# Front of a fused four-layer kernel: k, q, v projection order in tile 0, order of GpSimd's memsets, half of the first value copies on GpSimd, and seven unread products on TensorE

## The chip, the cores and the metric

One core of one Trainium2 chip runs the whole program. The metric is device time in microseconds (us) from one launch, lower is better. PE is TensorE, DVE is VectorE, ACT is ScalarE, POOL is GpSimd, SP is the queue that issues the transfers.

## The reference, cut to what matters

x has shape (2, 2048, 128). Four layers follow one another:

1. Causal linear attention with 16 heads of 8 columns: `phi_q = elu(x Wq^T)+1`, `phi_k = elu(x Wk^T)+1`, `V = x Wv^T`. Over chunks of 128 tokens, `A = (q k^T) * tril`, `num = A V + q S`, `den = rowsum(A) + q z + eps`, `out = num/den`, and then `S += k^T V`, `z += sum k`. The result goes through `Wo`, and the residual and a layer norm follow.
2. A linear layer on int8: x scaled by its global maximum, rounded, multiplied with int8 weights and scaled back; residual and norm.
3. A gated recurrence over time (`c = f c + i z`) with a norm inside; residual and norm.
4. A mixture of 8 experts (top 2) with a shared expert, computed for all experts; residual and norm.

The change touches only the start of layer 1, and computes the same values.

## The kernel before, in words

The 4096 tokens are 8 tiles of 512, a tile is 4 chunks of 128. Each engine has its own program, written out by hand in the order in which it issues; they meet at semaphores. The attention phase (0 to about 185 us) does, per tile, a front of projections and, per chunk, scores, masking, the products with the values and with the running state, the division and the projection with `Wo`. From 185 us on the other three layers run interleaved, tile by tile.

The start, engine by engine, with the names and lines that matter:

- **SP** loads x's tile 0, then Wq, Wk, Wv, Wo, small vectors, x's tile 1 and the large weights.
- **PE** waits for POOL's constants and for the four weights, turns them (`weights_turned`, a transpose each, helper line L1558), turns x (`x_transposed`), projects v into bank 6 (L1598, plain f32 products, two instructions each), q into bank 5 and k into bank 4 (`product3`, L1562, L1563, L1566: high by high, high by low, low by high), turns k back to token order (`k_transposed`), spreads three rows over the partitions (`rows_spread`, L1578), and begins chunk 0: `score` (L1633), `key_values` (L1644), tile 1's x, `from_state` (L1650), `attend` (L1675), `from_first_half`. Then come `project_v(1)`, `score(1)`, `key_values(1)` and `project_q(1)`, and the next chunk.
- **ACT** copies the turned weights and x out of PSUM (L454, L471, L473), copies v to `v_tok` (L481), takes exp of q and k (L488, L493), and copies the values of the 16 heads of a tile into the block layout `v_own` that `attend` reads: `own_values(t, p, b)`, four copies (L515) for each b in 0 to 3. b of 0 and 1 feed the first half of `attend`, b of 2 and 3 the second. `front_ktok` copies the turned keys.
- **DVE** splits weights and x into high and low parts (L1046, L1048, L1221), makes the causal mask's spans (L1095), and makes q and k: `min(exp, 1)` (L1066, L1076) and `max(x, 0) + that` (L1071, L1081). `first_heads` makes k's head blocks 0 and 1 (L1088).
- **POOL** writes the constants, sets `v_tok` to ones, cuts the causal mask, zeroes the state, zeroes `k_first` and `v_own` for both buffers (`attention_zeros(0)` and `(1)`, L824, L825, L828), makes k's head blocks 2 and 3 (`split_heads`, L855), and then makes the low part of x's tile 1 (`x_low(1)`, L820), without which PE may not start `project_q(1)`.

`score` of tile 0 waits until all four head blocks are there:

```python
if n == 0:
    pe.wait_ge(s["kheads_p"], 4 * (t + 1))
    pe.wait_ge(s["q_ready"], t + 1)
```

## Time and profile before

| | |
|---|---|
| median of 3 runs | 542.87 us (542.49 to 543.17) |
| the profiled execution | 542.71 us, of which the span of its instructions is 541.0 us |
| PE busy | 492.3 us (91%), 4293 matmuls |
| PE weight load | 396.5 us (73%) |
| DVE busy | 400.4 us (74%) |
| ACT busy | 323.8 us (60%) |
| POOL busy | 304.4 us (56%) |
| mean granted clock of PE | 0.977 of full speed |

Busy time is the sum over an engine's instructions. The granted clock is 1.00 at 2.4 GHz and 0.50 at 1.2 GHz. The profile also tells, for each wait, which instruction of which engine released it. Times below count from the first instruction of the span.

### The profile page before, as it was taken

How to read it: one execution, taken by the hardware profiler on the slowest of the kernel's cores; microseconds unless marked ns; L12 is line 12 of the kernel's file. 1: busy time of each engine (PE TensorE's matmuls, PEld its weight loads, DVE VectorE, ACT ScalarE, POOL GpSimd, SP SyncE). 2: the span in 40 equal slices, each digit the busy share in tenths (PEclk: the TensorE clock that was granted, in tenths of full speed). 3: DMA queues.
4: the chain of work that ended last, by engine and by line, in shares of the span. 5: the costliest groups of instructions: out<-in, count | busy, mean ns of one | idle time of the engine just before them, and what ended most of it. 6: DMA issues, size and time to landing. Idle time of an engine off the chain costs nothing. (4 is left out here: it accounts for less than half of the span.)

```text
span 541.0 us, 12686 instructions
## 1 busy us (share of the span) xinstructions
PE 492.3 (91%) x4293; PEld 396.5 (73%) x4293; DVE 400.4 (74%) x1110; ACT 323.8 (60%) x712; POOL 304.4 (56%) x411
## 2 busy tenths in 40 slices
PE   4899999999999697879999999999999999999994
PEld 3788888888887565666777777777777777777783
DVE  3376587686696776867877977977977886878685
ACT  4564765765763334357667667658658657666653
POOL 8444464463463214166576576676676676557563
PEclk9699999999999889989999999999999999999998
DMA  5610000000000000000000000000000000000001
GB/s 146 152 34 1 22 22 3 22 22 3 2 4 2 1 1 2 1 1 0 2 0 3 19 1 1 21 1 2 19 2 1 21 0 2 21 1 1 21 0 40
DMA packets 15078, 8.37 MB, mean 15 GB/s; under 512 B 1603, under 2 KB 15014, under 8 KB 15014
## 3 DMA queue, kind: packets, MB, share of 16 engines
q1 hardware_dynamic: 15014, 7.56, 5.3%
q8 instruction: 34, 0.56, 0.4%
q14 instruction: 30, 0.25, 0.2%
HBM read 5.46 MB, written 2.10 MB: 14 GB/s over the span
## 5 line engine op out<-in xcount | busy, mean ns | idle before, releaser
L993 POOL TENSOR_TENSOR hid_lo<-hid,hid_hi 128x512 fp32r<-128x512 f32 (+1 forms) x111 | 143.6, 1295 | 99.0 <-ACT hid_hi L699 94.9
L1440 DVE TENSOR_TENSOR gu<-bank0to,w_bc 128x512 f32<-128x512 f32 x88 | 60.7, 689 | 32.9 <-PE bank0to L1566 31.2
L1562 PE MATMUL bank0to<-x3T_hi,w_hi 128*128 128x512 f32 (+1 forms) x192 | 79.0, 411 | 0.0
L1566 PE MATMUL bank0to<-x3T_lo,w_hi 128*128 128x512 f32 (+1 forms) x192 | 76.3, 398 | 0.0
L1563 PE MATMUL bank0to<-x3T_hi,w_lo 128*128 128x512 f32 (+1 forms) x192 | 76.2, 397 | 0.0
L699 ACT ACTIVATE hid_hi<-hid 128x512 fp32r<-128x512 f32 (+1 forms) x112 | 69.9, 624 | 7.4 <-DVE hid L1448 6.1
L1102 DVE TENSOR_TENSOR scores<-bank0to,causal_half 128x768 f32<-128x768 f32 x32 | 30.6, 957 | 45.9 <-PE bank0to L1633 45.7
L1444 DVE TENSOR_TENSOR hid<-gu,bank0to 128x512 f32<-128x512 f32 x64 | 44.0, 688 | 20.4 <-ACT bank0to L688 18.7
L688 ACT ACTIVATE bank0to<-bank0to 128x512 f32<-128x512 f32 x64 | 37.6, 587 | 30.1 <-PE bank0to L1566 30.0
L1562 PE MATMUL bank<-hid_hi,w_hi 128*128 128x512 f32 (+1 forms) x112 | 45.0, 402 | 0.0
L1566 PE MATMUL bank<-hid_lo,w_hi 128*128 128x512 f32 (+1 forms) x112 | 44.4, 397 | 0.1
L1563 PE MATMUL bank<-hid_hi,w_lo 128*128 128x512 f32 (+1 forms) x112 | 44.5, 397 | 0.0
L1566 PEld LDWEIGHTS bank0to<-x3T_lo,w_hi 128*128 128x128 f32 (+1 forms) x192 | 36.1, 188 | 9.2 <-DVE x3T_lo L1370 0.3
L515 ACT ACTIVATE v_own<-v_tok 32x128 f32<-32x128 f32 x128 | 40.5, 316 | 3.0
L1563 PEld LDWEIGHTS bank0to<-x3T_hi,w_lo 128*128 128x128 f32 (+1 forms) x192 | 36.2, 189 | 7.4
L1562 PEld LDWEIGHTS bank0to<-x3T_hi,w_hi 128*128 128x128 f32 (+1 forms) x192 | 36.1, 188 | 7.3
L1633 PE MATMUL bank0to<-qT,k_heads 32*128 32x64 f32 (+1 forms) x1024 | 36.2, 277 | 0.0
L1633 PEld LDWEIGHTS bank0to<-qT,k_heads 32*128 32x128 f32 x1024 | 32.6, 190 | 4.4 <-issue 1.3
L952 POOL TENSOR_TENSOR rstd<-var_eps,minus_half 128x4 f32<-128x4 f32 x27 | 30.4, 1127 | 4.0
L1675 PE MATMUL bank<-scores,v_own 128*36 128x64 f32 (+1 forms) x1024 | 30.0, 213 | 0.0
L1675 PEld LDWEIGHTS bank<-scores,v_own 128*36 128x36 f32 x1024 | 26.4, 117 | 4.7 <-issue 0.3
L863 POOL TENSOR_SCALAR a_var<-a_mv 128x4 f32<-128x4 f32 x7 | 1.4, 195 | 46.7 <-DVE a_mv L1156 46.7
(240 smaller groups left out, 1187.0 us busy)
## 6 DMA issues: line engine op xcount, KB each, us to landing
x_cur<-in_L_attn_x_dram SPq DMA_DIRECT2D x8, 256.0 KB, 2.8
out_dram<-x SPq DMA_DIRECT2D x7, 256.0 KB, 2.3
w_ff<-in_L_ffn_W_dram SPq DMA_DIRECT2D x2, 704.0 KB, 5.8
w_ff<-in_L_ffn_W_dram SPq DMA_DIRECT2D x8, 88.0 KB, 5.2
w_ff<-in_L_ffn_Ws_dram SPq DMA_DIRECT2D x2, 176.0 KB, 6.1
w_nat<-in_L_attn_W_dram SPq DMA_DIRECT2D x1, 256.0 KB, 3.5
out_dram<-x SPq DMA_DIRECT2D x2, 128.0 KB, 1.8
w_raw<-in_L_ffn_weight_int_dram SPq DMA_DIRECT2D x1, 128.0 KB, 4.3
```

Source lines behind the costliest of these rows:

```text
L515: nc.scalar.activation(v_own[p][32 * r:32 * r + 32, :, QUADS * b:QUADS * (b + 1), r, 0:D], v_tok[p][32 * b:32 * b + 32, :, r::4, 0:D], ACT ...
L688: nc.scalar.activation(ps_g[j % 3][:], ps_g[j % 3][:], ACT.Silu).then_inc(s["silu_ready"], 1)
L699: nc.scalar.activation(hid_hi[b][0:m], hid[b][0:m], ACT.Copy).then_inc(s["hi_ready"], 1)
L993: nc.gpsimd.tensor_tensor(hid_lo[b][0:m], hid[b][0:m], hid_hi[b][0:m].bitcast(F32), ALU.subtract)\
L1102: nc.vector.tensor_tensor(scores[:], ps_scores, causal_half[:].unsqueeze(1).to_broadcast([P, QUADS, SCORES]), ALU.mult).then_inc(s["masked ...
L1440: nc.vector.tensor_tensor(gu[j % 2][:], ps_u[j % 2][:], w_bc[p][:], ALU.mult)\
L1444: nc.vector.tensor_tensor(hid[b][:], gu[j % 2][:], ps_g[j % 3][:], ALU.mult)\
L1562: nc.tensor.matmul(o, w1, x_hi, start=first, stop=False)
L1563: nc.tensor.matmul(o, w0, x_hi, start=False, stop=False)
L1566: return nc.tensor.matmul(o, w1, x_lo, start=False, stop=last)
L1633: ins = nc.tensor.matmul(ps_scores[:, g, at:at + span], k_heads[p][rows, 4 * n + b, :, :].rearrange("p r j -> p (r j)"), qT[p][rows, end - ...
L1675: ins = nc.tensor.matmul(ps_numT[rows, end - size:end], v_own[p][:, n, QUADS * b + g, :, :].rearrange("p r d -> p (r d)"), scores[:, g, at ...
```

## The change

In tile 0, PE projects k first, then q, then v. `project_k(0)` now waits for the high part of x and the split weights alone, and for x's low part only ahead of its third product. `rows_spread` stands behind the first `score`. PE multiplies the identity by itself into bank 3, which nobody reads before `score` overwrites it: five times ahead of `weights_turned` and twice behind `x_transposed(0)` (`keep_warm`). ACT and DVE follow the new order; DVE makes head block 0 ahead of q and block 1 behind it. POOL runs `attention_zeros(0)` first of its longer memsets, runs `attention_zeros(1)` only behind `split_heads(0)`, and between these makes the eight copies of `own_values` with b of 2 and 3 of tile 0, which ACT no longer makes. `attend` of chunk 0 waits for ACT's 8 copies in its first half and for POOL's 8 in its second; later counts are 8 lower. The semaphore `one_set` is folded into `z_set`.

```diff
...
@@ -476,7 +476,9 @@
                 act.wait_ge(s["v_ps"], t + 1)
                 if t > 1:
                     act.wait_ge(s["kv_ps"], SUB * (t - 1))
-                    act.wait_ge(s["vown_ready"], 16 * (t - 1))
+                    act.wait_ge(s["vown_ready"], 16 * (t - 1) - 8)
+                    if t == 2:
+                        act.wait_ge(s["vown_pool"], 8)
                 act.wait_ge(s["v_ones"], 2)
                 nc.scalar.activation(v_tok[p][:].rearrange("p s h d -> p (s h) d")[:, :, 0:D],
                                      bank_v(t)[:].rearrange("p (n d) -> p n d", d=D), ACT.Copy)\
@@ -564,14 +566,12 @@
 
             weights_out(0)
             front_x(0)
+            front_k(0)
+            front_q(0)
             front_v(0, 0)
-            front_q(0)
-            front_k(0)
             for b in range(2):
                 own_values(0, 0, b)
             front_ktok(0, 0)
-            for b in range(2, 4):
-                own_values(0, 0, b)
             rows_out()
             front_x(1)
             for i in range(PAIRS):
@@ -790,29 +790,21 @@
...
             nc.gpsimd.memset(minus_half[:], -0.5).then_inc(s["consts_ready"], 1)
             pool.wait_ge(s["consts_ready"], 1)
             nc.gpsimd.memset(w_ff[96:P, W_COLS - P:W_COLS], 0.0).then_inc(s["ff_pad_zero"], 1)
             pool.wait_ge(s["ff_pad_zero"], 1)
-            for p in range(2):
-                nc.gpsimd.memset(v_tok[p][:], 1.0).then_inc(s["v_ones"], 1)
-
-            for r in range(4):
-                part = causal[32 * r:32 * r + 32, :]
-                nc.gpsimd.affine_select(out=part, in_=part, compare_op=ALU.is_ge, fill=0.0, base=0,
-                                        pattern=[[1, HALF]], channel_multiplier=-1).then_inc(s["span_set"], 1)
-                pool.wait_ge(s["span_set"], r + 1)
             def x_low(t):
                 pool.wait_ge(s["xThi_ready"], t + 1)
                 pool.wait_ge(s["k_ps"], t)
@@ -828,15 +820,21 @@
                     nc.gpsimd.memset(v_own[p][32 * r:32 * r + 32, :, :, r, D:DV], 1.0).then_inc(s["vown_set"], 1)
                     pool.wait_ge(s["vown_set"], 5 * p + 2 + r)
 
+            attention_zeros(0)
+            for p in range(2):
+                nc.gpsimd.memset(v_tok[p][:], 1.0).then_inc(s["v_ones"], 1)
+
+            for r in range(4):
+                part = causal[32 * r:32 * r + 32, :]
+                nc.gpsimd.affine_select(out=part, in_=part, compare_op=ALU.is_ge, fill=0.0, base=0,
+                                        pattern=[[1, HALF]], channel_multiplier=-1).then_inc(s["span_set"], 1)
+                pool.wait_ge(s["span_set"], r + 1)
             nc.gpsimd.memset(state[:], 0.0).then_inc(s["state_zero"], 1)
             nc.gpsimd.memset(carry[:], 0.0).then_inc(s["state_zero"], 1)
             nc.gpsimd.memset(keep[:], 1.0).then_inc(s["state_zero"], 1)
             nc.gpsimd.memset(kv_own[:], 0.0).then_inc(s["state_zero"], 1)
             pool.wait_ge(s["state_zero"], 4)
             nc.gpsimd.memset(keep[:, TPB // 2 - 1:TPB // 2], 0.0).then_inc(s["state_zero"], 1)
-            attention_zeros(0)
-            attention_zeros(1)
-
             def keep_residual(t, p):
                 pool.wait_ge(s["x_loaded"], 16 * (t + 1))
                 if not (isinstance(t, int) and t == 0):
@@ -893,6 +891,17 @@
 
             pool.wait_ge(s["quad_ready"], 1)
             split_heads(0, 0)
+            pool.wait_ge(s["v_ready"], 1)
+            pool.wait_ge(s["vown_set"], 5)
+            pool.wait_ge(s["kheads_p"], 4)
+            for b in (2, 3):
+                for r in range(4):
+                    if b > 2 or r:
+                        pool.wait_ge(s["vown_pool"], 4 * b + r - 8)
+                    nc.gpsimd.tensor_copy(v_own[0][32 * r:32 * r + 32, :, QUADS * b:QUADS * (b + 1), r, 0:D],
+                                          v_tok[0][32 * b:32 * b + 32, :, r::4, 0:D]).then_inc(s["vown_pool"], 1)
+            pool.wait_ge(s["vown_pool"], 8)
+            attention_zeros(1)
             x_low(1)
             pool.wait_ge(s["rows_bc_ready"], 1)
             keep_residual(0, 0)
@@ -1081,10 +1090,10 @@
                 nc.vector.scalar_tensor_tensor(kT[p][:], bank_k(t)[:], 0.0, exp_k[:], ALU.max, ALU.add)\
                   .then_inc(s["k_ready"], 1)
 
-            def first_heads():
+            def first_heads(part):
 
                 dve.wait_ge(s["k_ready"], 1)
-                for r in range(2):
+                for r in (part,):
                     nc.vector.tensor_scalar(k_heads[0][:, :, r, :], kT[0][:].rearrange("p (q j) -> p q j", j=32),
                                             in_quad[:, r:r + 1], None, ALU.mult).then_inc(s["kheads_p"], 1)
 
@@ -1221,9 +1230,10 @@
             nc.vector.tensor_tensor(xT_lo[:], xT[:], xT_hi[:].bitcast(F32), ALU.subtract).then_inc(s["xTlo_ready"], 1)
             dve.wait_ge(s["quad_ready"], 1)
             causal_spans()
+            front_k(0, 0)
+            first_heads(0)
             front_q(0, 0)
-            front_k(0, 0)
-            first_heads()
+            first_heads(1)
             parameters()
             mask(0)
             keep_values(0)
@@ -1604,13 +1614,16 @@
                 if t:
                     pe.wait_ge(s["v_ready"], t + 1)
                 pe.wait_ge(s["xTlo_ready"], t + 1)
-                pe.wait_ge(s["wT_split"], 1)
                 product3(ps_proj[:], wT_hi[:, 0, :], wT_lo[:, 0, :], xT_hi[:], xT_lo[:], True, True).then_inc(s["q_ps"], 1)
 
             def project_k(t):
                 if t:
                     pe.wait_ge(s["q_ready"], t + 1)
-                product3(bank_k(t)[:], wT_hi[:, 1, :], wT_lo[:, 1, :], xT_hi[:], xT_lo[:], True, True).then_inc(s["k_ps"], 1)
+                else:
+                    pe.wait_ge(s["xThi_ready"], 1)
+                    pe.wait_ge(s["wT_split"], 1)
+                product3(bank_k(t)[:], wT_hi[:, 1, :], wT_lo[:, 1, :], xT_hi[:], xT_lo[:], True, True,
+                         None if t else ("xTlo_ready", 1)).then_inc(s["k_ps"], 1)
 
             def k_transposed(t, p):
                 pe.wait_ge(s["q_ready"], t + 1)
@@ -1665,8 +1678,10 @@
                 sums_times_q(kv_own[:, 0], n, p, HALF, False, True).then_inc(s["state_used"], 1)
 
             def attend(c, n, p, t, h):
-                if n == 0:
-                    pe.wait_ge(s["vown_ready"], 16 * t + 8 * (h + 1))
+                if n == 0 and t == 0:
+                    pe.wait_ge(s[("vown_ready", "vown_pool")[h]], 8)
+                elif n == 0:
+                    pe.wait_ge(s["vown_ready"], 16 * t + 8 * h)
                 pe.wait_ge(s["masked"], c + 1)
                 for b, at, size in spans(h):
                     for g in range(QUADS):
@@ -1729,17 +1744,24 @@
                     if c == NC - 2:
                         w8_turned()
 
+            def keep_warm(n):
+
+                for _ in range(n):
+                    nc.tensor.matmul(pb[3][:, 0:P], ident[:], ident[:], start=True, stop=True)
+
             pe.wait_ge(s["consts_ready"], 1)
+            keep_warm(5)
             weights_turned(0)
             x_transposed(0, 0)
+            keep_warm(2)
             pe.wait_ge(s["w_tr_copied"], 1)
+            project_k(0)
+            project_q(0)
             project_v(0)
-            project_q(0)
-            project_k(0)
             k_transposed(0, 0)
-            rows_spread()
             pe.wait_ge(s["state_zero"], 5)
             score(0, 0, 0, 0)
+            rows_spread()
             key_values(0, 0, 0, 0)
             x_transposed(1, 1)
             for i in range(PAIRS):
```

**PE's order at the start** (bank4 holds k, bank5 q, bank6 v of tile 0). Before:

```order
L1558 MATMUL bank0to3<-ident,w_nat 128x128 x4
L1558 MATMUL bank5<-ident,x_cur0 128x128 x4
L1598 MATMUL bank6<-wT,xT 128x128 x4
L1562 MATMUL bank5<-xT_hi,wT_hi 128x512
L1563 MATMUL bank5<-xT_hi,wT_lo 128x512
L1566 MATMUL bank5<-xT_lo,wT_hi 128x512
L1562 MATMUL bank4<-xT_hi,wT_hi 128x512
L1563 MATMUL bank4<-xT_hi,wT_lo 128x512
L1566 MATMUL bank4<-xT_lo,wT_hi 128x512
L1558 MATMUL bank5<-ident,kT0 128x128 x4
L1578 MATMUL bank7<-rows,ones_row 128x384
L1633 MATMUL bank0to3<-qT0,k_heads0 128x64 x4
```

Now:

```order
L1750 MATMUL bank0to3<-ident 128x128 x5
L1568 MATMUL bank0to3<-ident,w_nat 128x128 x4
L1568 MATMUL bank5<-ident,x_cur0 128x128 x4
L1750 MATMUL bank0to3<-ident 128x128 x2
L1572 MATMUL bank4<-xT_hi,wT_hi 128x512
L1573 MATMUL bank4<-xT_hi,wT_lo 128x512
L1576 MATMUL bank4<-xT_lo,wT_hi 128x512
L1572 MATMUL bank5<-xT_hi,wT_hi 128x512
L1573 MATMUL bank5<-xT_hi,wT_lo 128x512
L1576 MATMUL bank5<-xT_lo,wT_hi 128x512
L1608 MATMUL bank6<-wT,xT 128x128 x4
L1568 MATMUL bank5<-ident,kT0 128x128 x4
```

Two groups of unread products are new, v has gone from first to last of the projections, and nothing is left between the turned keys and the scores: the three rows (L1588 now) follow the scores.

**POOL's order ahead of the low part of x's tile 1** (`k_first0` and `v_own0` are tile 0's buffers, the ones with 1 are tile 1's). Before:

```order
L824 MEMSET k_first0 128x512
L825 MEMSET v_own0 128x2304
L828 MEMSET v_own0 32x64 x4
L824 MEMSET k_first1 128x512
L825 MEMSET v_own1 128x2304
L828 MEMSET v_own1 32x64 x4
L855 TENSOR_SCALAR k_heads0<-kT0,in_quad 128x16x32 x2
L820 TENSOR_TENSOR xT_lo<-xT,xT_hi 128x512
```

Now:

```order
L853 TENSOR_SCALAR k_heads0<-kT0,in_quad 128x16x32 x2
L901 COPY v_own0<-v_tok0 32x4x4x8 x8
L816 MEMSET k_first1 128x512
L817 MEMSET v_own1 128x2304
L820 MEMSET v_own1 32x64 x4
L812 TENSOR_TENSOR xT_lo<-xT,xT_hi 128x512
```

The first three rows of before have gone to the front, right behind the constants. Tile 1's zeros and the eight copies now lie between the head blocks of tile 0 and the low part of x's tile 1.

## Rows read from the trace of the kernel before

**Rows 1.** Stretches of the span: length, PE busy, granted clock, DMA share, GB/s.
```profile
15.00:24.70 9.70, 9.61 (x87) 0.50 0.76 145
```

**Rows 2.** A stretch, all engines busy in turn, then clock, DMA, GB/s.
```profile
25.00:178.00 153.00, 147.97 (x2617) 130.26 (x2617) 109.78 (x334) 90.40 (x247) 73.66 (x124) 1.00 0.05 13
```

**Rows 3.** Timeline of PE, start of the span: start, length, instructions, idle before and releaser.
```profile
5.10 1.08 PE L1558 MATMUL bank0to<-ident,w_nat 128*128 128x128 f32 x4 [5.10 <-DMA w_nat<-in_L_attn_Wo_dram]
...
7.82 2.05 PE L1598 MATMUL bank<-wT,xT 128*128 128x128 f32 x8 [0.78 <-ACT xT L471]
...
15.09 1.08 PE L1558 MATMUL bank<-ident,kT 128*128 128x128 f32 x4 [3.13 <-DVE kT L1081]
16.10 1.64 PE L1578 MATMUL bank<-rows,ones_row 1*128 1x384 f32 x2
16.97 2.32 PE L1633 MATMUL bank0to<-qT,k_heads 32*128 32x64 f32 x32
...
22.19 1.55 PE L1675 MATMUL bank<-scores,v_own 128*36 128x64 f32 x32
```

**Rows 4.** Timeline of ACT, start of the span.
```profile
12.00 0.60 ACT L493 ACTIVATE exp_k<-bank 128x512 f32<-128x512 f32 x1 [0.22 <-PE bank L1566]
12.49 2.69 ACT L515 ACTIVATE v_own<-v_tok 32x128 f32<-32x128 f32 x8
```

**Rows 5.** Timeline of DVE, start of the span.
```profile
2.62 0.18 DVE L1041 TENSOR_REDUCE in_quad<-head_of 128x4 f32<-128x16 f32 x1 [2.62 <-POOL minus_half L804]
...
8.20 0.69 DVE L1221 TENSOR_TENSOR xT_lo<-xT,xT_hi 128x512 fp32r<-128x512 f32 x1
8.80 0.78 DVE L1095 COPY causal_half<-causal 128x64 f32<-128x64 f32 x4
11.88 1.27 DVE L1066 TENSOR_SCALAR exp_q<-exp_q 128x512 f32<-128x512 f32 x1 [2.31 <-ACT exp_q L488]
...
13.80 0.42 DVE L1076 TENSOR_SCALAR exp_k<-exp_k 128x512 f32<-128x512 f32 x1
14.25 0.69 DVE L1081 SCALAR_TENSOR_TENSOR kT<-bank,exp_k 128x512 f32<-128x512 f32 x1
14.98 1.33 DVE L1088 TENSOR_SCALAR k_heads<-kT,in_quad 128x512 f32<-128x512 f32 x2
```

**Rows 6.** Timeline of POOL, start of the span.
```profile
6.51 0.52 POOL L824 MEMSET k_first<- 128x512 f32 x1
...
10.38 0.53 POOL L824 MEMSET k_first<- 128x512 f32 x1
10.85 2.03 POOL L825 MEMSET v_own<- 128x2304 f32 x1
...
15.23 1.64 POOL L855 TENSOR_SCALAR k_heads<-kT,in_quad 128x512 f32<-128x512 f32 x2 [0.86 <-DVE kT L1081]
22.70 1.26 POOL L820 TENSOR_TENSOR xT_lo<-xT,xT_hi 128x512 fp32r<-128x512 f32 x1 [5.84 <-ACT xT_hi L473]
...
26.10 0.61 POOL L881 CAST w_hi<-w_ff 128x176 fp32r<-128x176 f32 x2
```

**Rows 7.** Timeline of PE, once its clock is full.
```profile
27.22 0.48 PE L1562 MATMUL bank<-xT_hi,wT_hi 128*128 128x512 f32 x1
...
28.70 0.92 PE L1675 MATMUL bank<-scores,v_own 128*36 128x64 f32 x32
...
36.71 0.60 PE L1558 MATMUL bank<-ident,kT 128*128 128x128 f32 x4
...
43.16 0.92 PE L1675 MATMUL bank<-scores,v_own 128*36 128x64 f32 x32
...
45.52 1.09 PE L1633 MATMUL bank0to<-qT,k_heads 32*128 32x64 f32 x32
...
47.26 0.49 PE L1562 MATMUL bank<-xT_hi,wT_hi 128*128 128x512 f32 x1
```

**Rows 8.** A stretch after the attention: length, PE busy, granted clock, DMA.
```profile
233.00:237.00 4.00, 4.00 (x15) 0.57 0.02 4
```

18 lines of the change are left out of this document (9 added, 9 removed).

## The prediction

> **What bounds the kernel now.** I read the stretches of the span first. From 25 to 178 us PE is busy for 148.0 of 153 us at a granted clock of 1.00, and no other engine comes near [rows 2]. The attention phase is PE's own work at full clock, so whatever PE is ahead of time when it enters, it keeps; behind it come layers with other waits, but none of them waits for something that comes at a fixed time. The change can therefore be read at one point, the start of chunk 1's `attend`, at 28.70 now [rows 7].
>
> Ahead of that point PE does not work at its rate. PE's timeline shows four things [rows 3]: it waits for the last of the four weights until 5.10; it pauses for 3.13 us ahead of the turned keys, released by DVE's `kT`; its first scores start at 16.97; and its work there is slow. The scores take 2.32 us, later the same 32 take 1.09 [rows 7]. The stretch from 15.0 to 24.7 has PE busy for 9.61 of 9.70 us at a clock of 0.50, that is 1.2 GHz [rows 1]. Before this stretch lies the pause, and the work is the same as in later chunks.
>
> What makes the pause? DVE's and ACT's timelines tell. ACT takes exp of k at 12.00, the last of its row [rows 4]; DVE first makes q, and q's minimum, which takes 0.42 us for k, takes 1.27 us [rows 5]. POOL is then inside the memset of 10.85, 2.03 us long [rows 6]. `kT` ends at 14.94, DVE's head blocks at 16.31, POOL's head blocks, which start at 15.23 and take 1.64, at 16.87 [rows 5, 6], and the scores follow 0.1 later.
>
> **The change, step by step.** *Five unread products.* They may start when the constants are there, 2.6 [rows 5]. A product is two instructions, and eight took 2.05 us [rows 3], so ten take 2.6 and end at 5.2, against the weights at 5.10. Bounds: they cost nothing, or 0.3 if the first is slow in starting. I take 0. *Two more* need 1.0 us behind x's transposes (7.0), and end at 8.0, ahead of 8.2, when x's high part is there (DVE's L1221 waits for it [rows 5]). Cost 0. Whether any of the seven also brings the full clock earlier I count at nothing.
>
> *k first.* Two products at 8.2, the third behind x's low part at 8.89 [rows 5]; one takes 0.49 at full clock [rows 7], 0.65 at half, so k is there at 9.5 and its exp (0.60 [rows 4]) at 10.1. DVE's mask spans must wait for POOL: `attention_zeros(0)`, from 6.51 to 10.38, 3.87 us [rows 6], now stands ahead of the causal cuts, which so end at 9.0. The spans take 0.78 [rows 5] and end at 9.8, just ahead of exp. POOL's list up to the heads is as long as before without tile 1's zeros, so it is through at 10.4. k's minimum (0.42, or up to 0.3 held) ends at 10.5 to 10.8, `kT` (0.69) at 11.4. Before it was 14.94.
>
> *q behind it.* Head block 0 takes 0.67 (half of 1.33 [rows 5]), to 12.1. Now q's minimum meets POOL's two head blocks, 11.5 to 13.1: 0.42 if it gets in between them, up to 0.85 more if it does not (1.27 less 0.42 [rows 5]). `qT` ends at 13.2 to 14.0, head block 1 at 13.9 to 14.7. I take 14.1 for the first score, 2.9 us earlier than 16.97. The GPSIMD Engine Reference of the Trainium skill (Key points) says that GpSimd shares its SBUF interfaces with VectorE and contends with instructions in a 2-port mode; the 1.27 of this trace agrees, and if that hit both minima in full the forecast's saving would be 3.0 us.
>
> *The clock.* PE's pause now lies between the end of v and `qT`. q ends at 10 to 10.9, v (2.05 at half, half of that at full) at 11.0 to 12.2, the turned keys start at 13.2 to 14.0: a pause of 1.0 to 3.0, likeliest 1.7, against 3.13. I take it that the clock stays at full. The turned keys took 1.08 at half and take 0.60 at full [rows 3, 7]. TensorE: Matmul & The Clock Gate of the Trainium skill (Part 4: PE-mode transpose) says that the full clock does not engage for transposes; these two rows differ, and the measurement decides. By the page three groups of four would keep their slow length, and the saving would shrink by 1.4 us.
>
> *To the first `attend`.* The scores end at 15.2, the three rows (0.9 at half, from 16.10 to 16.97 [rows 3]) take 0.5. The next wait is for the turned keys' copies on ACT, which stand behind eight value copies: v is copied at 12.5, the eight take 2.69 [rows 4], two more of 0.6 bring it to 16.3. From there to `attend` the same work took about 3.0 at half, so 1.5: 17.8, instead of 22.19, 4.4 earlier. ACT's other eight copies are gone; nothing on ACT waits for that.
>
> *POOL's eight copies.* The trace of before has no such copy. From below: a cast of 128x176 takes 0.31, two in 0.61 [rows 6], and ACT's own copy is 0.34 [rows 4]; from above: a head block of 128x512, four times the elements, takes 0.82 [rows 6]. I take 0.31, the nearest in size. From 14.1, behind head block 1, they end at 16.6; the second half of `attend` needs them at 18.2. Cover 1.6. At 0.82 they end at 20.7, and `attend` loses 2.5.
>
> *What is late next: x's low part of tile 1.* It stands behind POOL's copies and tile 1's zeros now. 16.6 + 3.9 + 1.26 [rows 6] = 21.8. PE asks for it 4.1 us behind `attend` (43.16 to 47.26 [rows 7], with two small items too many), at 21.9. Nothing is left of its cover. From `project_q(1)` to the next `attend` are 1.5 us (27.22 to 28.70 [rows 7]): 23.4, so 5.3 us ahead. With the late ends (first score at 14.7, copies at 0.4, POOL slowed by DVE as much as DVE by POOL, 0.5) it is 3.9 to 4.0 ahead. I take 4.7. Later counts of the waits are the same waits; costed at nothing.
>
> **Sum.** 542.71 of the profiled execution less 4.7 is 538.0; the median is 0.16 above that execution, so the forecast is **538.2 us**, own range 537.2 to 539.2. 0.2% is 1.1 us, about what a measurement can tell from no change.
>
> **The rivals.** *The clock falls all the same.* If q's minimum is held and v is early, the pause is near 3 us, what it was. Then the scores take 2.3 from 14.1, the rows 0.9, the rest 3.0 to `attend` at 20.3, and chunk 0 another 6.5 as now (22.19 to 28.70): 26.8, 1.9 ahead; 1.3 to 3.0 with the late ends and with a clock that rises sooner. Time 541.0, range 539.8 to 541.5. For it: the pause is only 0.1 to 2 us shorter. Chance 0.25.
>
> *The moved schedule also loses a slow stretch later.* Between 233 and 237 the mean clock is 0.57 with PE busy throughout [rows 8], so 3.4 us ran at half, 1.7 us lost, behind another pause. Everything there now comes some 5 us earlier, and where the clock falls may change. Without that stretch 536.5; range 535.5 to 537.2. It can also go the other way, which is inside the ranges above. Chance 0.15.
>
> *The lead is not kept.* Against it is [rows 2]; for it only that a transfer or POOL's weight splitting might not come forward. 542.8. Chance 0.04.
>
> *Slower, by POOL's copies.* They read and write runs of 8 numbers on 32 partitions, for which no row exists. `attend` of chunk 1 comes at 14.1 + 8p + 3.9 + 1.26 + 1.5, so it is where it was at p = 1.0 us a copy, and each 0.1 above costs 0.8: at 1.2 us, 544.5. Against it: a head block with four times the elements takes 0.82 [rows 6]. Chance 0.03.
>
> The forecast keeps 0.53. The range for 8 in 10 leaves out the outer part of the second rival and the last ones: 536.0 to 541.0. Faster by over 0.2%: 0.53 + 0.15 + 0.25, less 0.01, 0.92; within 0.2%: 0.05; slower: 0.03.
>
> **What would show it.** Right: `kT` at 11.4, first score near 14.1 at about 1.1 us for the 32, a granted clock of 1.00 from 12 to 25, POOL's copies near 0.31, `attend` at 17.8 and 23.4 to 24.8. Wrong: a clock of 0.50 behind 14, a wait of PE for POOL's `v_own` or `xT_lo` beyond 1 us, weights turned later than 5.4, or a lead at chunk 1 that isn't there at 178.

## The result and the profile after

The changed kernel takes **541.14 us** (median of 6 runs, 540.17 to 542.61) against 542.94 for the kernel before on the same chip: ratio 0.997, 95% interval 0.9958 to 0.9982, so 1.8 us less. Forecast were 538.2, with a range of 536.0 to 541.0; the time is 0.14 above its upper end. The profiled execution took 542.61, the slowest of the six. Its span, 540.8, is 0.2 below that of the kernel before, and this is the first thing to keep in mind: the spans of the six executions of this one kernel go from 538.3 to 540.8, and the trace shows the longest.

PE's timeline from the start of the span (it answers to [rows 3] and to the first of [rows 7]):

```profile
2.66 2.50 PE L1750 MATMUL bank0to<-ident 128*128 128x128 f32 x10 [2.66 <-POOL minus_half L804]
5.00 1.11 PE L1568 MATMUL bank0to<-ident,w_nat 128*128 128x128 f32 x4
...
8.77 0.48 PE L1572 MATMUL bank<-xT_hi,wT_hi 128*128 128x512 f32 x1 [1.22 <-DVE wT_lo L1057]
...
10.36 1.05 PE L1608 MATMUL bank<-wT,xT 128*128 128x128 f32 x8
13.92 1.11 PE L1568 MATMUL bank<-ident,kT 128*128 128x128 f32 x4 [2.51 <-DVE qT L1080]
14.96 1.93 PE L1646 MATMUL bank0to<-qT,k_heads 32*128 32x64 f32 x32
16.69 1.62 PE L1588 MATMUL bank<-rows,ones_row 1*128 1x384 f32 x2
18.24 0.85 PE L1657 MATMUL bank<-v_tok,k_first 128*128 128x144 f32 x2
...
21.21 1.55 PE L1690 MATMUL bank<-scores,v_own 128*36 128x64 f32 x32
...
27.84 0.92 PE L1690 MATMUL bank<-scores,v_own 128*36 128x64 f32 x32
```

The unread products end where the weights arrive, and the products for k, q and v run at the full pace (v takes 1.05, in [rows 3] 2.05). Then PE pauses for 2.51 us, and behind the pause everything is slow again: the clock's records have 0.50 from 13.95 to 24.19. The stretch from 14 to 25 (columns as in [rows 2]) has PE busy throughout:

```profile
14.00:25.00 11.00, 11.00 (x100) 9.12 (x102) 2.44 (x6) 3.84 (x10) 9.17 (x21) 0.54 0.83 168
```

The first score is 2.0 us earlier than before, `attend` of chunk 0 1.0 (21.21 for 22.19), `attend` of chunk 1 0.86 (27.84 for 28.70).

The timelines of DVE and of POOL at the same place (for [rows 5, 6]):

```profile
6.79 1.11 DVE L1055 CAST wT_hi<-wT 128x512 fp32r<-128x512 f32 x1 [3.97 <-ACT wT L454]
7.93 0.69 DVE L1057 TENSOR_TENSOR wT_lo<-wT,wT_hi 128x512 fp32r<-128x512 f32 x1
...
9.78 1.31 DVE L1104 COPY causal_half<-causal 128x64 f32<-128x64 f32 x4 [0.51 <-POOL causal L829]
...
11.59 0.69 DVE L1090 SCALAR_TENSOR_TENSOR kT<-bank,exp_k 128x512 f32<-128x512 f32 x1
...
12.72 0.42 DVE L1075 TENSOR_SCALAR exp_q<-exp_q 128x512 f32<-128x512 f32 x1
13.17 0.69 DVE L1080 SCALAR_TENSOR_TENSOR qT<-bank,exp_q 128x512 f32<-128x512 f32 x1
13.78 0.80 DVE L1097 TENSOR_SCALAR k_heads<-kT,in_quad 128x512 f32<-128x512 f32 x1
```

```profile
6.51 1.11 POOL L825 MEMSET v_tok<- 128x576 f32 x2
7.55 2.12 POOL L829 TENSOR_SCALAR_AFFINE_SELECT causal<-causal 32x64 f32<-32x64 f32 x4
...
14.74 2.78 POOL L901 COPY v_own<-v_tok 32x128 f32<-32x128 f32 x8 [0.45 <-DVE k_heads L1097]
```

DVE's cast of the weights lies beside POOL's memset of `v_tok` and takes 1.11. So k's product starts at 8.77, not at 8.2. POOL's causal cuts take 2.12 beside DVE's work (1.15 in the kernel before, where DVE was idle), DVE waits 0.51 for them, and `kT` ends at 12.28. q's minimum is not held at all (0.42). POOL's copies take 0.35 each.

The last instruction of layer 1's phase that I followed, DVE's `amax` at 189.9 before, is 0.91 ahead, the first tile's end at 270.9 is 0.94 ahead, the last one's 0.22.

### The profile page after: what moved, and what is told of

It reads as the page before. It is cut to its first block and busy times, and to the rows that moved or that the text cites. A ratio compares the mean times of both kernels' runs of the same rounds, so it can differ in the third digit from the quotient of the medians.

```text
span 540.8 us, 12707 instructions
## 1 busy us (share of the span) xinstructions
PE 493.9 (91%) x4307; PEld 397.6 (74%) x4307; DVE 400.6 (74%) x1110; ACT 321.4 (59%) x704; POOL 307.8 (57%) x419
## 5 line engine op out<-in xcount | busy, mean ns | idle before, releaser
L517 ACT ACTIVATE v_own<-v_tok 32x128 f32<-32x128 f32 x120 | 38.0, 317 | 2.9
L853 POOL TENSOR_SCALAR k_heads<-kT,in_quad 128x512 f32<-128x512 f32 x30 | 20.8, 714 | 12.6 <-DVE kT L1090 11.4
```

The costliest lines, as they stand in the source:

```text
L517: nc.scalar.activation(v_own[p][32 * r:32 * r + 32, :, QUADS * b:QUADS * (b + 1), r, 0:D], v_tok[p][32 * b:32 * b + 32, :, r::4, 0:D], ACT ...
```

## The experiments

Each was compared with the kernel before on its chip, and the chips differ (the kernel before has 542.6 to 543.7 on them), so runs are held against one another by their ratios. A ratio is not the quotient of the two medians; the two can differ by up to 0.002. "Lead" is how much earlier an instruction comes than in the trace of the kernel before. The kernels are the changed kernel with the edit shown, unless told otherwise.

**1. The change, unedited**, for a second trace and a second median.

> The changed kernel once more, unedited. Theory A (the clock falls in PE's pause of 2.5 us between v and the turned keys, and stays at half for about 10 us): the same pause and the same fall, at a moment that may differ by some us from 13.95; where it falls later or not at all, the run is shorter by up to 3 us. Median near 541.1, single runs 540 to 542.6. Theory B (the lead is lost to holds between DVE and POOL, the clock matters little): the runs differ by under 0.5 us whatever the clock does.

541.31 us (9 runs), ratio 0.997, interval 0.9954 to 0.9986. The trace falls to half clock at 14.02 and has `attend` of chunk 1 at 27.84 again. The nine spans go from 536.6 to 540.9; as theory A has it, the four longest (540.7 to 540.9) have the lowest mean clocks (0.974 to 0.978), the other five 0.980 to 0.983. This trace is again one of the long ones.

**2. The pause filled**: nine more unread products between v and the turned keys.

```diff
             project_v(0)
+            keep_warm(9)
             k_transposed(0, 0)
```

> Nine more unread products in PE's pause between v and the turned keys, about 2.2 us. Theory A: the clock stays at 1.00 from k's products on, the 32 first scores take 1.1 instead of 1.9 us, the first attend starts at 18.2 instead of 21.2, chunk 1's at about 24 instead of 27.8, and the time is 537.5 (536.8 to 538.5). Theory B: the first scores start no earlier, attend of chunk 1 within 0.5 us of 27.8, time 541.

540.91 us (6 runs), ratio 0.9953, interval 0.9939 to 0.9968. PE's timeline:

```profile
14.66 1.09 PE L1646 MATMUL bank0to<-qT,k_heads 32*128 32x64 f32 x32
...
203.63 1.12 PE L1568 MATMUL bank<-ident,x 128*128 128x128 f32 x4 [1.74 <-ACT x L587]
204.40 3.22 PE L1783 MATMUL bank0to<-w_hi,wT_hi 128*128 128x512 f32 x8
```

The start is what the clock theory says: full pace through it, `attend` at 17.92 and 24.16, a lead of 4.5 that is still 4.38 at `amax`. The time is not: 540.9 for 537.5, and only 0.4 below run 1's on the same chip, with intervals that overlap. (Three of the six executions also took 2.6 to 3.0 us outside of the span of instructions, the others 1.9 to 2.0. Why is open.) In this trace the clock falls at 203, behind another pause of 1.74 us, where the trace of before has none. The lead is 2.95 at 271 and 2.34 at the end. PE also waits 0.69 for POOL's low part of x's second tile, ahead of chunk 1.

**3. Without the seven unread products.**

```diff
-            keep_warm(5)
...
-            keep_warm(2)
```

> The changed kernel without its seven unread products, the rest as it is. Theory A: k's and q's products run at half clock, each 0.43 instead of 0.23 us apart, k is there 0.2 to 0.8 later, v ends near 12.4 and PE's pause shrinks to under 2 us; time 541.0 to 542.0, at most 0.8 slower than with them. If the unread products were what the change gains by: 542.9, the time of the kernel before.

542.07 us (12 runs), ratio 0.9971, interval 0.9953 to 0.9989: by the ratio as good as the change, by the median 0.8 behind run 1 on the same chip. Now k's, q's and v's products run at half pace until 13.3, so v is late, the pause shrinks to 0.60, and turned keys (0.66) and scores (1.09, from 14.68) are at full pace; the clock falls at 16.55, behind PE's wait of 1.39 for ACT's `k_first`. `attend` of chunk 1 is at 27.25. In these traces the unread products make the projections quick and the pause long.

**4. The rows in the pause**: `rows_spread` behind v instead of behind the first score.

```diff
             project_v(0)
+            rows_spread()
             k_transposed(0, 0)
             pe.wait_ge(s["state_zero"], 5)
             score(0, 0, 0, 0)
-            rows_spread()
```

> The product that spreads the three rows moved from behind the first scores into PE's pause behind v. It took 1.55 us at half clock between the scores and key_values (16.69 to 18.24). If it lies on the path: key_values starts at 16.7 and the time is 539.6 (1.5 less), more if the product also keeps the clock up. If key_values waits for ACT's copies of the turned keys anyway: those ended at 16.1 in the changed kernel, so at most 0 to 0.3 less would be gained, 541.

541.65 us (5 runs), ratio 0.9968, interval 0.9956 to 0.998. `key_values` starts at 16.67 instead of 18.24, `attend` is at 19.64 and 25.52, a lead of 3.18 until `amax`. The rows themselves are 1.57 of the 2.3 that it is ahead of the change's trace; the rest comes from a half-clock stretch of 6.8 us (14.10 to 20.93) instead of 10.2. The lead is 1.63 at 271, again with a fall, at 205.25. By the ratio nothing is gained on the change.

**5. POOL's causal cuts ahead of the ones in `v_tok`.**

```diff
             attention_zeros(0)
-            for p in range(2):
-                nc.gpsimd.memset(v_tok[p][:], 1.0).then_inc(s["v_ones"], 1)
-
             for r in range(4):
...
                 pool.wait_ge(s["span_set"], r + 1)
+            for p in range(2):
+                nc.gpsimd.memset(v_tok[p][:], 1.0).then_inc(s["v_ones"], 1)
```

> The changed kernel with POOL's causal cuts ahead of its v_tok memsets. In the changed kernel the cast of the weights on DVE took 1.11 us beside the v_tok memsets (0.46 before), and DVE then waited 0.5 us for the causal cuts. If these holds are on the path: k's products start at 8.2 instead of 8.8, kT is there near 11.2 instead of 12.3, the first score starts near 13.9 instead of 15.0. With a clock that falls all the same the time is 540.2 (0.9 less than the changed kernel), with one that stays up 537. If the holds are covered by something else: 541.1.

542.11 us (12 runs), ratio 0.9992, interval 0.9982 to 1.0003. DVE's timeline, then POOL's:

```profile
6.95 0.43 DVE L1055 CAST wT_hi<-wT 128x512 fp32r<-128x512 f32 x1 [4.14 <-ACT wT L454]
...
8.90 1.88 DVE L1104 COPY causal_half<-causal 128x64 f32<-128x64 f32 x4
```

```profile
6.50 1.71 POOL L826 TENSOR_SCALAR_AFFINE_SELECT causal<-causal 32x64 f32<-32x64 f32 x4
8.27 1.11 POOL L830 MEMSET v_tok<- 128x576 f32 x2
```

The cast has its 0.43 back. The spans now lie beside the memset and take 1.88, still `kT` is there 0.31 earlier and the first score at 14.37 instead of 14.96; the other 0.3 is the clock, which falls at 14.76, behind the turned keys (0.66 for 1.11). The trace leads by 2.6 until `amax`. Then it loses 1.5 at a fall at 205.91 and 0.6 at 282 and 350, and ends 0.58 ahead. The median is no better than the change's: eleven of the twelve spans lie between 539.8 and 540.6, with mean clocks of 0.976 to 0.978, so in time this order of POOL isn't shown to help.

**6. ACT makes all 16 copies**, POOL none.

```diff
             front_ktok(0, 0)
+            for b in range(2, 4):
+                own_values(0, 0, b)
             rows_out()
...
             split_heads(0, 0)
-            pool.wait_ge(s["v_ready"], 1)
...
             attention_zeros(1)
```

> The changed kernel with all sixteen value copies on ACT again. Theory A (PE's half clock sets the start of attend, 21.2): ACT's last eight copies end at 18.9, ahead of it, and nothing moves: 541.1, within 0.4. If POOL's copies carry part of the gain: 542 or more.

544.08 us (12 runs), ratio 1.0027, interval 1.0014 to 1.0041: 3 us slower than the change. Theory A is out; "542 or more" is met, but not for the reason given there. The trace is of the fastest of the twelve (541.25), and shows it all the same. DVE's timeline, then POOL's:

```profile
13.75 3.22 DVE L1087 TENSOR_SCALAR k_heads<-kT,in_quad 128x512 f32<-128x512 f32 x1
```

```profile
14.67 2.02 POOL L817 MEMSET v_own<- 128x2304 f32 x1
```

With nothing between, POOL's zeros of tile 1 run beside DVE's head block 1, which takes 3.22 us instead of 0.80. The first scores start at 17.07. In the change, POOL's wait for that head block and its copies hold these memsets back. The GPSIMD Engine Reference of the Trainium skill (Key points) has the shared SBUF interfaces of the two engines; these rows agree that the two hold each other up, with a memset on POOL's side; which mode VectorE's instruction ran in they don't show.

**7. The old order of the products**, v, q, k, all else as in the change.

```diff
+            project_v(0)
+            project_q(0)
             project_k(0)
-            project_q(0)
-            project_v(0)
```

ACT's fronts go in that order too; DVE makes q first.

> The changed kernel with v, q, k projected in the old order, the unread products, POOL's order and copies as changed. If k first is what moves the first score: it starts 1 us later than 14.96, near 16, and the time is 542.1 (up to 542.9). PE's pause then lies behind k and is about 2.9 us. If k first is worth nothing: 541.1.

542.15 us (12 runs), ratio 0.9997, interval 0.9986 to 1.0009: behind the change by 0.0027 of the time. First scores at 15.35. The trace, of one of the faster executions (541.53), has `attend` of chunk 1 at 27.08, ahead of the change's 27.84: its half-clock stretch is 6.8 us long, not 10.2. So the order's worth stands on the medians alone.

**8. The kernel before, with its pause filled**: 11 unread products behind k's projection, nothing else.

```diff
             project_k(0)
+            keep_warm(11)
             k_transposed(0, 0)
```

> The kernel before with one edit: eleven unread products in PE's pause of 3.1 us ahead of the turned keys. Theory A: the clock, full from 11 on in that trace, stays full; the first scores take 1.1 instead of 2.3, attend of chunk 0 starts at 20.1 (ACT's last value copies) instead of 22.2, and chunk 1's at about 26 instead of 28.7. Time 540.5 (539.5 to 541.5) if the lead is kept to the end. If a lead at the start is lost later, behind the attention: 541.5 to 542.9 with attend of chunk 1 at 26 all the same.

540.98 us (12 runs), ratio 0.9972, interval 0.9957 to 0.9987: one edit on the clock alone gives as much as the whole change. The turned keys take 0.60, the scores 1.09; `attend` of chunk 1 is at 26.38. The scores start at 17.45, later than in [rows 3], and that isn't the edit. DVE's and POOL's timelines in the kernel before, then the same two here:

```profile
6.86 0.46 DVE L1046 CAST wT_hi<-wT 128x512 fp32r<-128x512 f32 x1 [4.05 <-ACT wT L454]
```

```profile
6.98 2.30 POOL L825 MEMSET v_own<- 128x2304 f32 x1
```

```profile
6.97 2.31 DVE L1046 CAST wT_hi<-wT 128x512 fp32r<-128x512 f32 x1 [4.17 <-ACT wT L454]
```

```profile
6.98 2.02 POOL L825 MEMSET v_own<- 128x2304 f32 x1
```

The same two instructions meet in both. DVE's cast starts 0.1 later here and takes 2.31 instead of 0.46, and POOL's memset 2.02 instead of 2.30. So all that hangs on the cast is late, `kT` by 0.5. And k's products run at half pace here, from 12.1 to 13.6, so the clock was not full and then kept, as theory A has it; it is full by the turned keys.

**9. The kernel before, unedited**, for its second trace.

> The kernel before, unedited, for a second trace of it and for the spread of the comparison. It should come out at 542.5 to 543.2, ratio 1.000 within 0.001. Theory A (the half-clock stretch at 203 to 209 belongs to the kernels whose lead is large): this trace has none there, as the first has none, and POOL's slips at 282 and 350 are absent. Theory B (such stretches and slips differ from execution to execution of one kernel): this trace has one or another of them, or its falls lie elsewhere by more than 1 us.

542.71 us (11 runs), ratio 0.9999, interval 0.999 to 1.0007. Its PE timeline is not that of [rows 3, 7]:

```profile
11.64 0.63 PE L1566 MATMUL bank<-xT_lo,wT_hi 128*128 128x512 f32 x1
15.08 0.63 PE L1558 MATMUL bank<-ident,kT 128*128 128x128 f32 x4 [2.82 <-DVE kT L1081]
15.64 1.61 PE L1578 MATMUL bank<-rows,ones_row 1*128 1x384 f32 x2
...
27.42 0.92 PE L1675 MATMUL bank<-scores,v_own 128*36 128x64 f32 x32
...
206.83 1.12 PE L1558 MATMUL bank<-ident,x 128*128 128x128 f32 x4 [1.74 <-ACT x L587]
207.59 3.33 PE L1760 MATMUL bank0to<-w_hi,wT_hi 128*128 128x512 f32 x8
```

In this execution the clock is full behind the pause of 2.82 and falls 0.6 later; `attend` of chunk 1 is 1.28 ahead of [rows 7] with the same code (and 27.41 in run 16, whose start is the same too, so [rows 7] is the latest of three). And the stretch at 207, which I had put down to a large lead, is here in the kernel before: 1.21 ahead at `amax`, this execution is 0.40 behind at 271. Theory B holds. Measured from this trace the change's own is 0.42 later at chunk 1, and the leads of runs 2 and 4 at the end are 2.7 and 1.4.

**10. Order of POOL, rows in the pause, and six unread products** behind them: edits 4 and 5, with `keep_warm(6)` between rows and turned keys.

> The change, with the causal cuts ahead of the ones for v_tok on POOL, the rows spread ahead of the turned keys, and 6 unread products between the rows and the turned keys. Theory A (the start was short of clock, of rows and of the cast): first score at about 14.2 at the full pace (1.09), attend(0) at about 16.8 (after: 21.21), attend(1) at 22.8 to 23.5 with a wait for POOL's or ACT's part of the second tile, so 4.8 to 5.9 ahead of the kernel before at 60; about 2 of it is lost in the ramp between 190 and 270, as in the run with 9 unread products, so the time is 539.6 to 540.8. Rival (an engine beside PE sets the start, the rows move nothing): attend(1) at 24 as in the run with 9 unread products, time 540.9.

539.67 us (6 runs), ratio 0.9951, interval 0.9937 to 0.9965. First score 14.32 (1.09), `attend` at 17.10 and 23.82 behind a wait of 1.17 for POOL's low part of x's second tile; lead 4.9 at 60, 4.46 at 271, 3.87 at the end, with no fall at 203.

**11. The pause filled as in run 2, and five unread products in the later pause** of 1.74 us.

```diff
-        FILL = {("amax", 7): 3, ("x1 0", 7): 4, ("x1 1", 7): 17, (1, 2): 3, (0, 21): 7, (1, 12): 8, (1, 15): 4, (1, 17): 3, (1, 19): 3,
+        FILL = {("amax", 7): 3, ("x1 0", 7): 4, ("x1 1", 7): 17, (1, 2): 3, (0, 21): 7, ("out", 0): 5, (1, 12): 8, (1, 15): 4, (1, 17): 3, (1, 19): 3,
...
+            keep_warm(9)
             k_transposed(0, 0)
```

> The change with 9 unread products in the start's pause and 5 more in the ramp, in PE's idle 1.74 at 202 to 204. Theory A (1.5 of the lead goes with the clock's fall at 203): no fall there, and the lead over the kernel before is about 4.4 still at 270 (2.95 without the 5), time 539.4 to 540. Theory B (the lead goes elsewhere in the ramp, for instance with a wait on DVE or ACT): the lead at 270 stays at about 3, time 540.9, whatever the clock at 203 does.

539.32 us (6 runs), ratio 0.993, interval 0.9911 to 0.9948. The lead is 4.43 at chunk 31 and 6.30 at 271: there is no fall at 203, nor one like that at 233 in the trace of before ([rows 8]), so the lead grows by what that one cost (1.4; another 0.4 comes from a shorter stretch at 182). The five products are not what takes the second away: runs 12, 15 and 18 have them too, and a fall at 228 to 231.

**12. Run 10 with the five of run 11 in the later pause.**

> Both together: causal cuts first, rows ahead of the turned keys, 6 unread products in the pause, 5 in the ramp. Theory A: lead 4.8 to 5.9 at 60 and the same at 270, time 538 to 539.3. Theory B: no better than the run without the 5 in the ramp, 539.6 to 540.8.

537.84 us (6 runs), ratio 0.9923, interval 0.9901 to 0.9944. The profiled execution is the slowest of them (span 539.0, the median is 535.95): its clock falls at 22.5, behind PE's wait of 1.11 for POOL's `xT_lo`, and the lead drops to 3.3. Of this another 0.8 is gone at 203, with a half-clock stretch of 10.2 us from 182.90.

**13. The change, with the five in the later pause only** (the diff of run 11 without its second part).

> The change with nothing but the 5 unread products in the ramp's idle 1.74. Theory A (each execution has a clock's fall in that gap or not, and where it has one it costs 1.4): the gain is below 1 in the median, 540.2 to 541.2 against 541.2 for the change, with the start's half-clock stretch unchanged. Theory B (the 5 are worth 1.5 to 2 on their own, as they were behind the filled start): 539.2 to 539.8.

539.80 us (12 runs), ratio 0.9949, interval 0.9931 to 0.9968. PE's program up to 200 us is the change's own, word for word, but this execution goes another way:

```profile
8.75 0.77 PE L1572 MATMUL bank<-xT_hi,wT_hi 128*128 128x512 f32 x1 [0.99 <-DVE wT_lo L1057]
...
11.44 1.31 PE L1608 MATMUL bank<-wT,xT 128*128 128x128 f32 x8
13.89 0.66 PE L1568 MATMUL bank<-ident,kT 128*128 128x128 f32 x4 [1.14 <-DVE qT L1080]
14.65 1.09 PE L1646 MATMUL bank0to<-qT,k_heads 32*128 32x64 f32 x32
15.54 0.89 PE L1588 MATMUL bank<-rows,ones_row 1*128 1x384 f32 x2
17.28 0.51 PE L1657 MATMUL bank<-v_tok,k_first 128*128 128x144 f32 x2 [0.85 <-ACT k_first L505]
...
18.84 0.92 PE L1690 MATMUL bank<-scores,v_own 128*36 128x64 f32 x32
...
24.16 0.92 PE L1690 MATMUL bank<-scores,v_own 128*36 128x64 f32 x32
...
201.07 1.42 PE L1782 MATMUL bank0to<-w_hi,wT_hi 128*128 128x512 f32 x5
203.07 0.65 PE L1568 MATMUL bank<-ident,x 128*128 128x128 f32 x4 [0.58 <-ACT x L587]
```

And its stretches from 14 to 25 and 226 to 240 (columns as in [rows 2]):

```profile
14.00:25.00 11.00, 10.04 (x171) 8.54 (x171) 4.90 (x13) 6.77 (x18) 9.57 (x22) 1.00 0.77 158
...
226.00:240.00 14.00, 11.93 (x60) 9.56 (x61) 10.64 (x24) 8.29 (x17) 11.02 (x12) 1.00 0.01 1
```

The full pace comes later, within v's products; k, q and v are slower, the pause is shorter (1.14), and no fall follows it. `attend` of chunk 1 is 4.54 ahead of [rows 7], and the lead 4.95 at `amax`, 6.39 at 271, 5.84 at the end (span 535.1). The twelve spans lie in three heaps: 535.1 to 536.3 (3 of them, mean clocks 0.986 to 0.993), 537.8 to 538.0 (6, 0.979 to 0.983), 540.4 to 540.7 (3, 0.977). The trace is of the fastest. The time is that of theory B, but how much of it the five products bring this doesn't settle: what the start did differently they can't have caused, and the interval overlaps the change's.

**14. Run 2 again, unedited.**

> The kernel with 9 unread products in the start's pause, unedited, for a second trace and a second median. Theory A (the start's pause is worth about as much as forecast in the trace, and what is lost in the ramp depends on the execution): full clock through the start again (attend(1) within 0.5 of 24.16), and a half-clock stretch at 203 again or none, with the time between 539.5 and 541. Rival (the gain of the first look was of that one execution): attend(1) later than 25.

539.87 us (5 runs), ratio 0.9946, interval 0.9934 to 0.9957. `attend` of chunk 1 is at 24.18, the fall at 203 is there again, the lead 4.85 at `amax` and 3.35 at 271: 1.5 lost once more. The way there is another, though. Here k's, q's and v's products run at half pace, as in run 13, so the nine products start late and hold the turned keys until 14.60 (13.90 in run 2); the scores start at 15.13 instead of 14.66: a filling cut for a long pause is in the way in a short one. Here it costs nothing, as `attend` of chunk 0 is at 18.84 in run 13 too, which has no filling and the same late v.

**15. Run 12 again, unedited.**

> Causal cuts first, rows ahead of the turned keys, 6 unread products in the pause and 5 in the ramp, unedited, for a second median: 537.3 to 538.5, ratio 0.991 to 0.994. Its first trace had a half-clock stretch at 22.5 to 25.9, behind PE's wait for POOL's part of the second tile; this trace may have it or not, and without it attend(1) is at about 23.8 and the span 1.3 to 1.6 shorter than 539.0.

539.33 us (6 runs), above the 537.3 to 538.5 expected; ratio 0.9942, interval 0.9922 to 0.9963; `attend` of chunk 1 at 24.33. Now the clock falls for 3.4 us at 16.3 and at 227.9, not at 22.5 nor at 203.

**16. The kernel before with nine tiny memsets of an unread tile on POOL.** Some 0.6 to 0.7 of the lead goes at 282 and at 350 in every kernel with POOL's eight copies, and none in run 6, 8 or 9. POOL's program is nine instructions longer with them.

```diff
             split_heads(0, 0)
+            for i in range(9):
+                nc.gpsimd.memset(unread[:, i:i + 1], 0.0)
             x_low(1)
```

> The kernel before with nine tiny memsets of an unread tile on POOL behind its two head blocks, where POOL then waits 5.8 for x's high part: they cost nothing there, and make POOL's program as long as the change's (9 instructions more). Theory A (the lead's losses of 0.35 at 282 and 0.27 at 350, which every kernel with POOL's eight copies shows and none without, come from POOL's program being 9 instructions longer, so that its code is loaded at other points): this trace is level with an unedited trace of before until 271 apart from the clock's falls, and then 0.6 later, with POOL's var_eps at 282 at 0.61 instead of 0.19; time 543.2 to 543.7. Theory B (they come from the copies or the start's order): no loss at 282 and 350, time 542.9.

543.27 us (11 runs) against 543.74, ratio 1.0002, interval 0.999 to 1.0014. POOL's timeline, and under it the same place in the kernel before:

```profile
280.99 1.29 POOL L996 TENSOR_TENSOR hid_lo<-hid,hid_hi 128x512 fp32r<-128x512 f32 x1 [1.55 <-PE bank L1569]
282.37 0.58 POOL L950 TENSOR_SCALAR var_eps<-mv 128x4 f32<-128x4 f32 x1
```

```profile
280.72 1.28 POOL L993 TENSOR_TENSOR hid_lo<-hid,hid_hi 128x512 fp32r<-128x512 f32 x1 [1.26 <-ACT hid_hi L699]
282.08 0.19 POOL L947 TENSOR_SCALAR var_eps<-mv 128x4 f32<-128x4 f32 x1
```

The lead goes from 0.03 at 271 to -0.33 one tile later: the first loss is there. The longer `var_eps` is its sign but not its cause: its 0.39 more are given back two operations later, where `rstd` takes 1.03 for 1.41. POOL is 0.27 late already at `hid_lo`, and so are the copies of x on ACT behind it, for which PE waits 0.56 instead of 0.21. The second loss isn't there (-0.37 and -0.38 around 350). So half of theory A is shown, in this one trace: nine instructions that do nothing make POOL late 260 us on. The loads of instructions on queue 14 are at 281.6 here, at 285.7 in the kernel before and at 280.7 in the change; that they are the cause is likely, not shown. The time doesn't show 0.4.

**17. The change with all copies on ACT, and POOL's zeros held back**: run 6 with a wait.

```diff
             split_heads(0, 0)
+            pool.wait_ge(s["kheads_p"], 4)
             attention_zeros(1)
```

> The change with all 16 copies on ACT, and POOL waiting for DVE's head block 1 ahead of tile 1's zeros. Theory A (run 6 was slow by the zeros beside that head block alone): head block 1 takes 0.80 again, first score at 14.7 to 15.0, and, since POOL's program is about as short as before, no loss at 282 and 350: 0.6 less than the change, 540.4 to 540.9. Rival (ACT's eight copies delay k_tok, the second x or attend): 541.3 or more, with a wait of PE for ACT ahead of chunk 1.

540.84 us (8 runs) against 543.74, ratio 0.996, interval 0.9942 to 0.9979. DVE's timeline:

```profile
13.78 0.80 DVE L1088 TENSOR_SCALAR k_heads<-kT,in_quad 128x512 f32<-128x512 f32 x1
```

One wait gives run 6's 3 us back (ratio 0.996 for 1.0027, intervals far apart): the collision was all of it. The lead is 2.2 at 189.9 and 2.06 at the end, with no loss at 282 or 350. Against the change (0.997) the intervals overlap, so what POOL's copies bring beyond the delay of the zeros is nothing that these runs can tell.

**18. Run 12 with ACT's copies and that wait.**

> Run 12's kernel with ACT's copies and POOL's wait in place of POOL's copies. Theory A: first score as in run 12 (14.3), attend of chunk 1 at 23 to 23.8, no wait for xT_lo above 0.3 as POOL is 1.5 to 2.8 earlier with it, no loss at 282 and 350: 537.0 to 538.5. Rival (ACT becomes the wait ahead of attend's second half or of the second x): attend of chunk 1 at 24.5 or later, time 539 or more.

538.49 us (4 runs) against 543.74, ratio **0.9912**, interval 0.9892 to 0.9932, the lowest of the study, all four spans between 536.6 and 536.9. PE does wait for ACT, 0.62 in `attend` and 0.54 ahead of the second tile's v, where it waited 1.17 for POOL in run 10 and 1.11 in run 12; `attend` of chunk 1 is at 23.93, no earlier than with POOL's copies (23.82 in run 10).

Runs 10 to 15, 17 and 18 all beat the kernel before. The ratios of 10 to 15 and 18 are below the change's by 0.0019 to 0.0058, 1.0 to 3.1 us. The intervals of runs 11, 12, 14 and 18 lie apart from the change's (run 14's by 0.0001), those of 10, 13 and 15 don't. Among one another most overlap, so their order is not settled.

## Why the prediction was wrong

**The step that failed is "I take it that the clock stays at full".** In the change's trace and in its repeat it falls at the end of PE's pause (11.41 to 13.92, fall at 13.95; 14.02 in the repeat), and the rival "the clock falls all the same" names place and mechanism. It forecast 541.0; measured were 541.14 and 541.31. That agreement is partly luck: the rival put `attend` of chunk 1 at 26.8, at the latest 27.4, and the trace has 27.84, with a span only 0.2 below the kernel before's; the median lies lower because it is taken over other executions too. The pause itself was put at 1.0 to 3.0, likeliest 1.7; it was 2.51. Of its two ends one came as worked out (`qT` at 13.86) and the other early, since v was done at 11.4. Two edits that only put work there (runs 2 and 8) show the cause: with the pause filled the start behind it is at full pace. `attend` of chunk 1 is then at 24.16 in run 2 and at 24.18 in its repeat, in the range of 23.4 to 24.8 named for a right forecast, and run 8 takes 1.5 us off the kernel before with nothing else. The 20 traces bear it out, with one exception on either side. Of the twelve without unread products between projections and turned keys, eleven fall between 13.95 and 16.55 (not run 13); of the eight with them, one does (run 15, at 16.28). In time, filling the pause is worth 0.9 to 1.3 us over the change (ratios 0.9953 and 0.9946 for 0.997), of the 2.9 that the forecast missed by.

**But the clock isn't a property of the program.** I read one execution of before and took its stretches for the kernel's. Run 9 has its fall at 15.7 instead of 14.7 and another at 207. Its chunk 1 is at 27.42, so part of the 4.7 was counted against a late start. Run 13 goes through the change's own start without any fall, and lands at 18.84 and 24.16, a lead of 4.54 where 4.7 was forecast. So the forecast's start is one of the ways in which this program runs, and the rival's another. The median sees a mixture. The change's fifteen executions (run 1's included) show it: six have spans of 540.4 to 540.9 and mean clocks of 0.974 to 0.978, and both of its traces are among these; nine have 536.6 to 539.4 and 0.980 to 0.984. That is also why 0.2 between two profiled spans, 0.9 at chunk 1 and 1.8 between medians don't contradict one another.

**The other terms, in order.** *Unread products, 0*: they end at 5.16 and the turned weights start at 5.00, as forecast. That they bring the full clock earlier "I count at nothing" was wrong in kind: in this trace v took 1.05 for 2.05, which makes the pause longer, and without them the time is about the same (run 3, with an interval that overlaps). *k at 8.2*: 8.77, since DVE's cast took 1.11 beside POOL's moved memset; I had looked for POOL's hold on q's minimum, and it sat on the cast, on the spans (1.31 for 0.78) and on POOL's own cuts (2.12). Run 5 takes the cast's part away: `kT` 0.3 earlier. *`kT` at 11.4*: 12.28. *First score 14.1*: 14.96, outside 13.9 to 14.7; 14.65 in run 13. *Order of the products*: run 7's ratio is 0.0027 above the change's, so k first is worth about 1.5 us by the medians; the two traces, with stretches of 6.8 and 10.2 us at half clock, can't show it. *Rows, 0.5*: 0.89 at full clock and 1.55 at half, and in the change's trace they lie on the path to `key_values`; run 4 moves them away, and `key_values` comes 1.57 earlier. I had halved the 0.87 of [rows 3], where the scores' start overlapped them. *`attend` at 17.8*: 21.21, of which 0.86 is the late first score and 2.55 the slower way from there, 6.25 for 3.70. *POOL's copies, 0.31*: 0.35. (The upper bound, a head block, has four times the elements per partition and sixteen times in all.) But what followed them was not in the sum: runs 6 and 17 show that they keep its memsets off DVE; no run shows more. *x's low part, cover 0*: no wait in this trace, since PE came late; 0.69 in run 2, 1.17 in run 10.

**"Whatever PE is ahead of time, it keeps" holds to 178 and was too strong beyond.** In every trace but one the lead at chunk 3 is that at chunk 31 within 0.25. Run 8 loses 0.57 ahead of chunk 31, with a fall at 177.59. Every trace has a half-clock stretch that starts between 179 and 186, of 3.4 to 10.2 us; the four with 10.2 (runs 6, 8, 10, 12) lose 0.2 to 0.8 between `amax` and 203, which the forecast had no term for. From there to 271 the lead changes with the falls that the trace has: run 2 loses 1.4, run 14 1.5, run 4 1.5, run 9 1.6, all with a stretch at 203 to 207, and run 13, with none there and none at 233 where the trace of before has one, gains 1.4. I first thought that a larger lead calls up that stretch; run 9 refutes it. None of the five traces with five unread products in that pause (runs 11, 12, 13, 15, 18) has the fall there; of the fifteen without them six have it (2, 4, 5, 9, 14, 16) and nine don't. So it is likely, and not shown, that the products keep the clock up. Run 13's ratio is 0.0021 below the change's, 1.1 us, with intervals that overlap. Another 0.6 goes at 282 and 350 in the change, with the longer program of POOL: half of that is shown by run 16, in one trace.

**What stays open.** Why one execution falls in the pause and another doesn't, with the same program; which share of the change's executions does (six of fifteen look like the two traced ones); why nearly all of run 5's have the low clock; how POOL's longer program makes it late at 282, and what happens at 350. And filling the pause leaves 1.6 to 2.0 us of the miss in the median. The traces name terms for it (the late first score, the stretches near 182 and 203, the losses at 282 and 350), but no run prices them in time.

## What to carry to other kernels

A step of a forecast that says "the clock stays" needs more than one trace of the kernel before: read the falls in two executions, and price what differs. Where PE pauses at the end of a stretch at full pace, put work that is needed anyway or unread products into the pause itself (rows alone, run 4, left 1.67 of it, and the clock fell); making the work ahead of it faster only made the pause longer here. Count them for the short pause too: in run 14 nine held the first score up by 0.5. And if a memset of GpSimd is moved, list what VectorE does in those microseconds, one by one: here one wait of GpSimd was worth 3 us (run 17 against run 6).

## What the runs showed of the hardware

- With nine instructions more on GpSimd the loads of its code lie elsewhere (281.6 for 285.7), and its work 260 us later is 0.3 late (run 16, one trace).
- One program's executions come in heaps some 2.7 us apart (run 13: around 535.2, 537.9 and 540.4), and traces differ by stretches of 3.4, 6.8 or 10.2 us at half clock: the first score's surroundings had 10.24, 6.83, 3.41 or none.
- GpSimd's memsets and VectorE's instructions hold each other up: a cast of 128x512 took 0.43 beside GpSimd's cuts (run 5), 1.11 beside a memset and 2.31 in run 8; a head block 0.80 and 3.22; and GpSimd's cuts 1.15 alone, 1.71 and 2.12. With the same code on both engines a tenth of a microsecond decided which of the two was held: the cast at 6.86 took 0.46 and the memset at 6.98 took 2.30, the cast at 6.97 took 2.31 and the memset 2.02. And in eleven traces of the change and of edits of it the cast ended at 7.87 to 7.90, whether it began at 6.52 or at 7.18.
- Turned keys took 0.60 to 0.66 in most of these traces (0.66 in run 13) and 1.05 to 1.11 at half clock. TensorE: Matmul & The Clock Gate of the Trainium skill (Part 4: PE-mode transpose) has it that the full clock doesn't engage for transposes; these rows differ, and the measurement decides.
- The granted clock on a profile's page reads 1.00 ahead of the first fall that it records, while run 13's first six products take 0.63 to 0.77 instead of 0.39 to 0.51. At the start of a span the durations tell the clock.
